# Channel sums out of the Gram products, and one-row products padded to 128 rows

### Which function is being tuned?

```python
# layer 0 (per image, n = 4096 pixels)
theta_x = theta_w @ xf + theta_b;  phi_x = phi_w @ xf + phi_b;  g_x = g_w @ xf + g_b
y = (theta_x^T phi_x / n) g_x          # no softmax: needs only sum(x x^T) and sum(x) of an image
wy = w_w @ y + w_b
x = (wy - mean) * rsqrt(var + eps) * gamma + beta + x     # mean, var over images and pixels
# layer 1
attention = softmax(theta^T maxpool(phi));  out = maxpool(g) attention
x = gamma * (out_w @ out + out_b) + x
```

### What was edited?

Two columns of ones stand between the high and the low part of every tile, so that a tile is `[high 256 | ones 2 | low 256]`. The Gram product of a tile is now four passes in place of two (512 and 384 columns wide before; 258, 258, 258 and 130 after), into three PSUM banks an image in place of two, and a column of the result holds the channel sums. The adds on VectorE and their foldings go, and with them the ring's wait for the adds. The image products move from four banks to two. Products with a single row or a single column of weights get operands padded with zeros to 128 x 128, and their results are taken out with all 128 partitions. The phi/theta product gets its bias column as products of its own.

```diff
-OWN_A_CHUNK = 20
+OWN_A_CHUNK = 2 * NC + FIRST_STAGE + 3 * STAGE_STEP
...
+XW = 2 * C + 2
+SYMW = C + 2
+GRAM_A, GRAM_B, GRAM_C = 0, 1, 2
...
-        sums = sb("sums", [P, 2, TL, C])
-        half_s, tsum_s = sb("half", [P, TL // 2, C]), sb("tsum", [P, C])
...
-              nc.sbuf_tensor("xT", [P, XTR, TL, 2, C], F32R) as xT_t):
+              nc.sbuf_tensor("xT", [P, XTR, TL, XW], F32R) as xT_t):
...
+        def gram_bank(b, which):
+
+            return psum[:, 2 + 3 * (b % 2) + which]
...
-                    sp.wait_ge(acc_done, ADDS * (b - 1) + adds_with(c))
...
-            nc.gpsimd.memset(smc(S_ONE), 1.0 / HW)
+            nc.gpsimd.memset(xT_t[:, :, :, C:C + 2].bitcast(F32), 1.0).then_inc(ones_set, 1)
             nc.gpsimd.memset(smc(S_EPS), BN_EPS)
-            nc.gpsimd.memset(one[:], 1.0).then_inc(ones_set, 1)
+            nc.gpsimd.memset(one[:], 1.0)
+            nc.gpsimd.memset(zero_m[:], 0.0)
+            nc.gpsimd.memset(zero_q[:], 0.0)
+            nc.gpsimd.memset(zero_r[:], 0.0)
+            nc.gpsimd.memset(zero_bp[:], 0.0).then_inc(ones_set, 1)
+            pool.wait_ge(ones_set, 2)
+            pool.wait_ge(consts, 16 * len(early_consts))
+            nc.gpsimd.tensor_copy(zero_bp[:, 0:1], vc[:, V_BP:V_BP + 1]).then_inc(bp_set, 1)
...
-                    ins = nc.scalar.activation(hl[:, b % 2, m], psum[:, 4 + 2 * (b % 2) + m, C:2 * C], ACT.Copy, scale=1.0 / HW)
+                    ins = nc.scalar.activation(hl[:, b % 2, m], gram_bank(b, (GRAM_A, GRAM_B)[m])[:, 0:SYMW], ACT.Copy, scale=1.0 / HW)
...
-                    both = xT(n)[:, t].rearrange("p h c -> p (h c)")
-                    for m in range(KT):
-                        ins = nc.tensor.matmul(psum[:, 4 + 2 * (b % 2) + m, m * P:2 * C], both[:, m * P:(m + 1) * P],
-                                               both[:, m * P:2 * C], start=(c == 0 and t == 0), stop=(c == NC - 1 and t == TL - 1))
+                    first, last = c == 0 and t == 0, c == NC - 1 and t == TL - 1
+                    own = xT_t[:, n % XTR, t]
+                    low = own[:, C + 2:XW]
+                    nc.tensor.matmul(gram_bank(b, GRAM_C)[:, 0:SYMW], own[:, 0:P], own[:, 0:SYMW], start=first, stop=last)
+                    nc.tensor.matmul(gram_bank(b, GRAM_A)[:, 0:SYMW], low[:, 0:P], own[:, 0:SYMW], start=first, stop=False)
+                    nc.tensor.matmul(gram_bank(b, GRAM_B)[:, 0:SYMW], low[:, P:2 * P], own[:, 0:SYMW], start=first, stop=last)
+                    ins = nc.tensor.matmul(gram_bank(b, GRAM_A)[:, SYMW:SYMW + P + 2], own[:, P:2 * P], own[:, P:SYMW], start=False, stop=last)
...
-                    nc.tensor.matmul(psum[:, m, 0:C + 1], wp_s[:, m * P:(m + 1) * P], wtb_s[:], start=True, stop=True)
-                nc.tensor.matmul(psum[0:1, 2, 0:C + 1], vc[:, V_BP:V_BP + 1], wtb_s[:], start=True, stop=True).then_inc(q_mm, 1)
+                    nc.tensor.matmul(psum[:, 0, m * C:(m + 1) * C], wp_s[:, m * P:(m + 1) * P], wtb_s[:, 0:C], start=True, stop=True)
+                    nc.tensor.matmul(psum[:, 1, m:m + 1], wp_s[:, m * P:(m + 1) * P], wtb_s[:, C:C + 1], start=True, stop=True)
+                nc.tensor.matmul(psum[:, 1, KT:KT + C + 1], zero_bp[:], wtb_s[:], start=True, stop=True).then_inc(q_mm, 1)
...
-                    nc.tensor.transpose(psum[:, 1, C:C + P], s1[:, b % 2, 0, P:2 * P], ident[:])
-                    pe.wait_ge(tsum, b + 1)
-                    for k in range(KT):
-                        ins = nc.tensor.matmul(psum[:, 0, k:k + 1], tsum_s[:, k * P:(k + 1) * P], smc(S_ONE), start=True, stop=True)
+                    ins = nc.tensor.transpose(psum[:, 0, C:C + P], s1[:, b % 2, 0, P:2 * P], ident[:])
...
-                        ins = nc.tensor.matmul(psum[0:1, 2, C:C + P], smc(S_M + KT * b + k), wgT_s[:, k], start=(k == 0), stop=(k == KT - 1))
+                        ins = nc.tensor.matmul(psum[:, 1, C:C + P], zero_m[:, k], wgT_s[:, k], start=(k == 0), stop=(k == KT - 1))
...
-                        nc.tensor.matmul(psum[0:1, 0, C:C + P], q_s[:, k, C:C + 1], t1_s[:, k], start=(k == 0), stop=False)
-                    ins = nc.tensor.matmul(psum[0:1, 0, C:C + P], r_s[:, C:C + 1], gb_s[:], start=False, stop=True)
+                        nc.tensor.matmul(psum[:, 0, C:C + P], zero_q[:, k], t1_s[:, k], start=(k == 0), stop=False)
+                    ins = nc.tensor.matmul(psum[:, 0, C:C + P], zero_r[:], gb_s[:], start=False, stop=True)
...
-            def pixel_add(n):
-
-                b, c = divmod(n, NC)
-                total = sums[:, b % 2]
-                dve.wait_ge(xin[n % XRING], chunk_in(n))
-                if c == 1:
-                    first = n - 1
-                    if first == 0:
-                        for h in range(2):
-                            dve.wait_ge(xin_first[h], 16)
-                    else:
-                        dve.wait_ge(xin[first % XRING], chunk_in(first))
-                    if b >= 2:
-                        dve.wait_ge(tsum, b - 1)
-                    tt(total, xt_in[:, first % XRING], xt_in[:, n % XRING], ALU.add).then_inc(acc_done, 1)
-                else:
-                    dve.wait_ge(acc_done, ADDS * b + c - 1)
-                    tt(total, total, xt_in[:, n % XRING], ALU.add).then_inc(acc_done, 1)
-
-            def pixel_sum(b):
-                dve.wait_ge(acc_done, ADDS * (b + 1))
-                then(tt(half_s[:], sums[:, b % 2, 0:TL // 2], sums[:, b % 2, TL // 2:TL], ALU.add))
-                if b >= 1:
-
-                    dve.wait_ge(mid_mm, STAGES * (b - 1) + 1)
-                tt(tsum_s[:], half_s[:, 0], half_s[:, 1], ALU.add).then_inc(tsum, 1)
...
-                o, s, low = psum[:, 4 + 2 * (b % 2):6 + 2 * (b % 2)], s1[:, b % 2], hl[:, b % 2]
-                stt(s[:, 0], o[:, 0, 0:C], 1.0 / HW, low[:, 0], ALU.mult, ALU.add)
-                stt(s[:, 1, P:C], o[:, 1, P:C], 1.0 / HW, low[:, 1, P:C], ALU.mult, ALU.add)
+                s, low = s1[:, b % 2], hl[:, b % 2]
+                stt(s[:, 0], gram_bank(b, GRAM_C)[:, 0:SYMW], 1.0 / HW, low[:, 0], ALU.mult, ALU.add)
+                stt(s[:, 1, P:SYMW], gram_bank(b, GRAM_A)[:, SYMW:SYMW + P + 2], 1.0 / HW, low[:, 1, P:SYMW], ALU.mult, ALU.add)
...
-                    cp(smc(S_M + KT * b, KT), psum[:, 0, 0:KT])
-                    ins = tt(e_s[:], psum[:, 1].rearrange("p (k n) -> p k n", k=KT), s1[:, b % 2], ALU.add)
+                    if b == 0:
+                        dve.wait_ge(ones_set, 2)
+                    cp(smc(S_M + KT * b, KT), s1[:, b % 2, :, C])
+                    cp(zero_m[:, :, 0], s1[:, b % 2, :, C])
+                    ins = tt(e_s[:], psum[:, 0].rearrange("p (k n) -> p k n", k=KT), s1[:, b % 2, :, 0:C], ALU.add)
```

More of the change, by code:

```diff
@@ L40 @@
 XTR = 6
-ADDS = NC - 1
 X_LOADS = {20: 0, 22: 1, 24: 2, 26: 3, 27: 4, 28: 5, 30: 6, 31: 7}
@@ L103, in nonlocal_then_attention @@
         ident = sb("ident", [P, P])
+        zero_bp, zero_m = sb("zero_bp", [P, P]), sb("zero_m", [P, KT, P])
+        zero_q, zero_r = sb("zero_q", [P, KT, P]), sb("zero_r", [P, P])
         sm = sb("sm", [P, S_W])
         vc = sb("vc", [P, V_W])
-        one = sb("one", [1, 1])
+        one = sb("one", [P, 1])
         wp_s, wgT_s = sb("wp", [P, C]), sb("wgT", [P, KT, DV])
@@ L110, in nonlocal_then_attention @@
         wo_s, bgB_s = sb("wo", [P, C]), sb("bgB", [P, DV])
-        q_s, r_s = sb("q", [P, KT, C + 1]), sb("r", [1, C + 1])
-        sums = sb("sums", [P, 2, TL, C])
-        half_s, tsum_s = sb("half", [P, TL // 2, C]), sb("tsum", [P, C])
-        s1 = sb("s1", [P, 2, KT, C])
-        hl = sb("hl", [P, 2, KT, C])
+        q_s, r_s = sb("q", [P, KT, C]), sb("r", [P, C + 1])
+        s1 = sb("s1", [P, 2, KT, SYMW])
+        hl = sb("hl", [P, 2, KT, SYMW])
         e_s, t1_s = sb("e", [P, KT, C]), sb("t1", [P, KT, DV])
         vt_s, evt_s = sb("vt", [P, KT, DV]), sb("evt", [P, KT, DV])
[L118 to L123, removed]
+        gb_s = sb("gb", [P, DV])
+        vc_row, vc_own = sb("vc_row", [P, DV]), sb("vc_own", [P, DV])
+        vm_row, vm_neg = sb("vm_row", [P, DV]), sb("vm_neg", [P, DV])
+        y_own, dev_row = sb("y_own", [P, DV]), sb("dev_row", [P, DV])
+        dev_sum, dev_mean = sb("dev_sum", [P, DV]), sb("dev_mean", [P, DV])
+        y_mean = sb("y_mean", [P, DV])
         cov = sb("cov", [P, DV])
@@ L129, in nonlocal_then_attention @@
         wy_parts = sb("wy_parts", [P, 4 * D], F32R)
-        pre_row, pre_sum = sb("pre_row", [1, DV]), sb("pre_sum", [1, DV])
-        pre_mean, pre_y = sb("pre_mean", [1, DV]), sb("pre_y", [1, DV])
+        pre_row, pre_sum = sb("pre_row", [P, DV]), sb("pre_sum", [P, DV])
+        pre_mean, pre_y = sb("pre_mean", [P, DV]), sb("pre_y", [P, DV])
         wxh, wxl = sb("wxh", [P, C], F32R), sb("wxl", [P, C], F32R)
@@ L170, in nonlocal_then_attention @@
         tr_hi, tr_lo = sem("tr_hi"), sem("tr_lo")
-        acc_done = sem("acc_done")
-        tsum = sem("tsum")
-        ones_set = sem("ones_set")
```

(100 more changed lines are left out.)

### What did one profiled run look like?

How to read it: one execution, slowest core, us unless ns; L and a number is a source line. 1 busy time by engine, 2 the same in 40 slices (tenths; PEclk the granted TensorE clock), 3 DMA queues, 4 the chain that set the end, 5 groups by cost and what they waited for, 6 DMA issues and landing times.

```text
span 212.2 us, 2624 instructions; the slowest of 8 cores (209.1 to 212.2 us)
## 1 busy us (share of the span) xinstructions
PE 188.8 (89%) x906; PEld 144.7 (68%) x906; DVE 167.8 (79%) x256; ACT 109.2 (51%) x197; POOL 36.0 (17%) x44
## 2 busy tenths in 40 slices
PE   0599899999999997999999999987899889799972
PEld 0388578778977776778767757865566568478851
DVE  2299999999998999996665497888787898666442
ACT  4254567058424881024545287477877956637210
POOL 0000000000000000002636036100131333514400
PEclk9999999999999999999999999999659999999999
DMA  5999989998899980000000026000000004214112
GB/s 127 259 314 315 351 304 255 280 256 320 229 275 317 302 269 6 0 0 0 3 0 2 3 49 193 6 0 0 3 2 0 0 0 127 73 53 148 49 49 100
DMA packets 10814, 26.73 MB, mean 126 GB/s; under 512 B 1200, under 2 KB 2352, under 8 KB 10800
## 3 DMA queue, kind: packets, MB, share of 16 engines
q1 hardware_dynamic: 10800, 26.55, 41.1%
HBM read 24.19 MB, written 2.10 MB: 124 GB/s over the span
## 4 chain that ended last, share of the span: by engine, by line
PE 52%; DVE 23%; issue 10%; ACT 9%; DMA 3%; SPq 0%; ACTq 0%; DVEq 0%
PE psum L581 9%; PE psum L564 9%; PE psum L566 8%; PE psum L565 8%; DVE sums L970 7%; DVE xT L1038 4%; ACT psum L493 4%; DMA in_ring<-in_xT 3%; PE psum L816 3%; PE psum L848 2%; PE psum L633 2%; DVE sums L967 2%; PE psum L634 2%; DVE graw L1170 1%; ACT expT L512 1%
## 5 line engine op out<-in xcount | busy, mean ns | idle before, releaser
L581 PE MATMUL psum<-xT 128*128 128x512 f32 (+1 forms) x256 | 62.4, 395 | 10.9 <-DVE xT L1038 5.9
L581 PEld LDWEIGHTS psum<-xT 128*128 128x128 f32 x256 | 48.2, 201 | 22.1 <-DVE xT L1038 10.4
L1038 DVE TENSOR_TENSOR xT<-in_ring,xT 128x1024 fp32r<-128x1024 f32 x31 | 37.4, 1213 | 4.2 <-ACT xT L404 4.0
L404 ACT CAST xT<-in_ring 128x1024 fp32r<-128x1024 f32 x31 | 31.4, 1048 | 12.1 <-DMA in_ring<-in_xT 12.1
L970 DVE TENSOR_TENSOR sums<-sums,in_ring 128x1024 f32<-128x1024 f32 x24 | 29.1, 1212 | 0.0
L359 POOL TENSOR_SCALAR pT<-expT 128x1024 fp32r<-128x1024 f32 x16 | 19.0, 1189 | 49.2 <-ACT expT L512 49.2
L331 POOL TENSOR_TENSOR xs<-xl,xs 128x1024 fp32r<-128x1024 f32 x4 | 9.5, 2374 | 103.4 <-ACT xs L392 103.4
L1200 DVE TENSOR_TENSOR pT<-expT,pT 128x1024 fp32r<-128x1024 f32 x16 | 19.5, 1220 | 6.7 <-POOL pT L359 6.7
L512 ACT ACTIVATE expT<-psum 128x512 f32<-128x512 f32 x32 | 17.5, 597 | 10.6 <-PE psum L848 10.6
L1183 DVE TENSOR_REDUCE nmax<-psum 128x1 f32<-128x1024 f32 x16 | 19.5, 1219 | 4.3 <-PE psum L816 4.3
L493 ACT ACTIVATE psum<-psum,nmax 128x1024 f32<-128x1024 f32 x16 | 17.6, 1097 | 0.0
(11 more groups left out here) (202 smaller groups left out, 309.6 us busy)
## 6 DMA issues: line engine op xcount, KB each, us to landing
in_ring<-in_xT SPq DMA_DIRECT2D x31, 512.0 KB, 9.4
xl<-in_x SPq DMA_DIRECT2D x8, 512.0 KB, 9.8
xadd<-in_x SPq DMA_DIRECT2D x4, 512.0 KB, 5.1
out_y<-ostage SPq DMA_DIRECT2D x8, 256.0 KB, 2.7
in_ring<-in_xT SPq DMA_DIRECT2D x2, 256.0 KB, 2.8
theta<-theta SPq DMA_DIRECT2D x4, 64.0 KB, 2.0
w1T<-in_w1T SPq DMA_DIRECT2D x1, 192.0 KB, 7.5
wtb<-in_wtb SPq DMA_DIRECT2D x1, 128.5 KB, 9.5
```

What stands on the lines that cost most here:

```text
L404: nc.scalar.copy(xT(n)[:, :, 0], xt_in[:, n % XRING]).then_inc(tr_hi, 1)
L581: ins = nc.tensor.matmul(psum[:, 4 + 2 * (b % 2) + m, m * P:2 * C], both[:, m * P:(m + 1) * P], both[:, m * P:2 * C], start=(c == 0 and t ...
L1038: tt(xT(n)[:, :, 1], xt_in[:, n % XRING], xT(n)[:, :, 0], ALU.subtract).then_inc(tr_lo, 1)
```

### How long did it take before?

| | |
|---|---|
| time, median of 3 runs | 214.08 us (213.53 to 214.46) |
| time of the profiled execution | 213.98 us |
| span of its slowest core (core 7) | 212.2 us |
| spans of all cores | 209.1 to 212.2 us |
| TensorE matmul busy | 188.8 us (89%), 906 instructions |
| TensorE weight load busy | 144.7 us (68%), 906 instructions |
| VectorE busy | 167.8 us (79%) |
| ScalarE busy | 109.2 us (51%) |
| GpSimd busy | 36.0 us (17%) |
| last Gram product ends | 94.55 us |

### What was expected?

With the adds gone, TensorE's own work was taken to bound the Gram stretch. Gains of 4.5 us (gaps) and 5 us (image products) against 7.5 us more for Gram passes left some 2 us: 211.5 us, range 205.5 to 226.

### What happened to the run time?

The edit cost 1.1% of the run time.

The changed kernel takes 215.88 us (median of 4 runs, 214.32 to 216.75) against 213.93 us before: a ratio of 1.0106, 95% interval 1.0075 to 1.0136. It is slower by about 1%. (The ratio leaves out the run of 214.32 us, in which the two dies did not run alike.)

What follows compares the result with a forecast made beforehand.

Steps and rivals of the forecast that it cites:

- Where the kernel is bound: Input streaming up to 94.5 us: TensorE nearly as full as VectorE, so removing the adds gains only TensorE's gaps, about 4.5 us.
- The cheaper small products: Image products before and behind the Gram stretch: mean products go, one-row products get cheaper; about 1.2 us an image, 5 us in all.
- The price of four passes: Gram product of each tile: 0.52 us estimated, 2.07 us a chunk in place of 1.83, 7.5 us more over 32 chunks.
- The slow narrow pass of 0.22 us: Rival in the Gram product: 130-wide pass costs two 0.11 us passes, 0.64 us a tile, ending near 228 us; chance a third.
- the sum: Whole kernel: 4.5 us from gaps and 5 us from image products, against 7.5 us more for Gram passes; some 2 us gain.
- The favourable case near 207 us: Gram product's weight loads: if loads hide fully, the kernel takes near 207 us; no separate chance given.

### Why was the prediction wrong?

The prediction said 211.5 us, slightly faster; the measured time is 215.88 us, slower by 1.06% (0.75 to 1.36%).

The main cause is a collision of VectorE with GpSimd behind the Gram stretch (the stretch, up to about 90 us, in which the input streams through TensorE). The channel means used to be copied out of PSUM, in 0.16 us, while GpSimd split a part of x into its high and low part. Now they are copied out of the Gram sums in SBUF, and that copy stands until GpSimd's operation ends: 2.30 us. TensorE has nothing else to do and waits 2.0 us, on every core. On half of the cores the granted clock then fell (0.66 to 0.67 between 97 and 102 us), and on the same cores a later VectorE operation met another GpSimd split and TensorE waited 2.4 us more. (It was all four of these cores and none of the others, so the lower clock probably shifted the work there; no run tested that.) Those cores took 210.5 to 213.7 us, the others 204.9 to 207.2 us, and the slowest core is the metric. Two runs show it from both sides. One such SBUF copy added to the old kernel made it slower by 1.2%, 216.39 us against 213.6 us. The changed kernel with GpSimd's four operations given to idle VectorE took 206.82 us, 3.3% faster than before and 9.1 us less than the change, with TensorE busy for all 16.00 us from 92 to 108 us and the clock at 1.00 up to 120 us.

- **Where the kernel is bound: right.** The prediction said that the adds on VectorE are worth only TensorE's gaps, about 4.5 us. TensorE's waits for the split of the input between 10 and 95 us fell from 5.9 to 1.1 us on the slowest cores (5.1 to 6.5 us before and 0.3 to 3.1 us after, over all cores), and VectorE now waits 17.5 us for ScalarE there.
- **The cheaper small products: right.** It said about 1.2 us an image. The third product of an image took 2.75 us before (0.44 + 0.41 + 0.64 + 0.41 + 0.53 + 0.32) and takes 2.06 us with all operands at 128 rows, and the 0.34 us of the mean products are gone: 1.0 us from these two alone.
- **The price of four passes: mis-sized.** It set 0.14 us for a 258-wide pass and 0.10 us for the 130-wide one, 0.52 us a tile. The trace shows 0.17, 0.12, 0.12 and 0.06 us: 0.47 us a tile against 0.46 us before. Two chunks took 3.73 us against 3.65 us, which is about 1.3 us more over the 32 chunks in place of 7.5 us (the prediction's own 32 x 0.24 is 7.7). The slow narrow pass of 0.22 us, to which the prediction gave a third (0.36 for a slower kernel in all), did not come: the kernel got slower another way.
- **The step that failed:** the sum counted TensorE's passes alone behind the Gram stretch, and took that part to get only cheaper. The last Gram product ended about 4 us earlier (the next product started at 88.6 to 90.4 us instead of 93.4 to 94.6 us), more than forecast, so a faster kernel was due. On the slowest core it was lost behind it: 2.0 and 2.4 us of waits, and some 5 us at most to the clock (worked out from a mean of 0.67 over 97 to 102 us and 0.72 over 108 to 120 us: 5 x 0.33 + 12 x 0.28). The diff showed the moved operand, `psum[:, 0, 0:KT]` replaced by `s1[:, b % 2, :, C]`, and the old trace showed GpSimd busy at that moment and a neighbouring SBUF operation (`gwo`) at 1.47 us, which took 0.34 us in later runs where it met no split. Neither was priced.
- **The two errors** had opposite signs, so by luck the forecast missed by only 4.4 us although each was larger: the passes were over-priced by about 6 us, and the collision, 9.1 us by the run without GpSimd's splits, was not priced at all. The favourable case near 207 us, for which the prediction gives no sum, is close to what that run took.

Moving only the copies, or only the GpSimd work, did not cure it. With the copies moved ahead the next SBUF operation met the next GpSimd split, TensorE waited 2.5 us instead, and the kernel took 209.61 us. With GpSimd held back by one wait, three VectorE operations met three splits, TensorE waited 5.2 us, and it took 213.27 us.

The Trainium skill, page "SBUF — State Buffer", section "Who interferes with whom", says that VectorE and GpSimd share one pair of SBUF ports, that a copy, cast or tensor_scalar of VectorE in a two-port mode, or an operation with two SBUF inputs against a GpSimd operation that reads SBUF, takes it exclusively, and that the loser waits for the whole instruction, while an operation with at most one SBUF input outside those modes is not touched. The traces agree: SBUF to SBUF copy, cast and tensor_tensor took 2.30, 2.36 and 2.46 us under a split, the copy from PSUM 0.16 us. In which mode the copy and the cast ran, no trace shows.

Why the clock fell on four cores and not on the other four, behind the same 2.0 us wait, stays open. What the waits and the clock cost can be told apart by the time that a core takes from the start of the product behind its last Gram product to its end. In the old kernel, on a core at a clock of 1.00, this time was 115.6 us, and with the SBUF copy added (1.9 us of waits), also at 1.00, 118.2 us: the copy and its waits alone cost 2.6 us. With the copies moved ahead all cores waited 2.5 us; the two at 1.00 took 115.6 us, and four whose clock fell once there (mean 0.94 from 92 to 120 us) took 117.3 to 117.4 us: the fall cost 1.7 us.

### What carries over to other kernels?

When a change moves a small VectorE operand from PSUM to SBUF, look at what GpSimd does at that moment: the operation may last as long as GpSimd's instruction, whatever its own size. Moving one victim or delaying GpSimd only chose another victim here; move GpSimd's work to a stretch where VectorE has no chain that TensorE waits for, or to an engine that is idle there. Read the spans of all cores before the median: where half of the cores got faster and the other half slower, look for a new wait rather than for a slower engine.

### What did the runs show of the hardware that was not expected?

- A 128x2 copy took 0.16 or 2.30 us, depending on its source and on whether a GpSimd operation of 2.36 us was running; it ended 0.02 us after that operation. A scalar_tensor_tensor of VectorE with its operands in SBUF (`y_mean`, 0.28 us alone) waited likewise, 2.43 us.
- An fp32r pass 130 columns wide took 0.06 us and one 258 wide 0.12 us, each with weights of its own (the first of the four 0.17 us); the weight loads were then busy for all 10.00 us between 40 and 50 us.
- Passes with a single row of weights took 0.20 us, and 0.11 us when padded with zeros to 128 rows.
- TensorE's clock went from 2.4 to 1.2 GHz for a time behind waits, but not on every core. In the profiled executions it fell on two of eight cores behind waits of 1.2 and 0.7 us, on four behind 2.0 us, on six behind 2.5 us (0.72 to 0.84 between 102 and 108 us, and 1.00 on the other two) and on all eight behind 5.2 us (0.50 to 0.72).
